# First head pair of an attention block: who makes the normalising products, and when the second pair's squares and sums run

### Which function is being tuned?

```python
x = x + 0.5 * ffn(layernorm(x))
# attention on layernorm(x); 1024 tokens, 16 heads of 64
xn = (x - mu) * rsqrt(var + LN_EPS) * gamma
q, k, v = xn @ w_q, *split(xn @ w_kv)
k, v = concat([null_k, k]), concat([null_v, v])      # two null keys
q = q / max(norm(q), 1e-12) * q_scale                # per token and head
k = k / max(norm(k), 1e-12) * k_scale
sim = q @ k.T * 8 - slope * distance                 # causal
out = softmax(sim) @ v
x = x + out @ w_out
x = x + 0.5 * ffn(layernorm(x))
```

### What does the change do?

For pair 0, VectorE makes the products of all three groups; before, GpSimd made group 2's. GpSimd's squares of pair 1 wait until the three products are made. On GpSimd, NU.0 (the null keys' part) comes first. On VectorE, Cl0.0 and Cl1.0 stand ahead of the others, then ND.0 and Cl2.0, and the sums and limit of pair 1 (RS.1, RM.1) stand behind the third score step of pair 0. What pair 1's inverse square roots (NW.1, on GpSimd) wait for is RM.1, as before.

```diff
 DVE_ORDER = """
-    RS.0 RM.0 RS.1 Cl0.0 RM.1 Cl1.0 Cl2.0 ND.0 SM110.0 SM310.0 SM300.0 SM311.0 SM301.0 SM200.0 SM100.0 SM000.0 SM010.0
+    RS.0 RM.0 Cl0.0 Cl1.0 ND.0 Cl2.0 SM110.0 SM310.0 SM300.0 RS.1 RM.1 SM311.0 SM301.0 SM200.0 SM100.0 SM000.0 SM010.0
 POOL_ORDER = """
-    NM2.0 SQ0.1 SQ1.1 SQ2.1 NU.0 NW.1 NM1.1 NM0.1 SQ0.2 NM2.1 NU.1 SQ2.2 SQ1.2 NA.0 SQ1.3 NW.2 NU.2 TS.0 NM1.2 SQ2.3
+    NU.0 SQ0.1 SQ1.1 SQ2.1 NW.1 NM1.1 NM0.1 SQ0.2 NM2.1 NU.1 SQ2.2 SQ1.2 NA.0 SQ1.3 NW.2 NU.2 TS.0 NM1.2 SQ2.3
...
-        FIRST_BY_DVE = (0, 1)
+        FIRST_BY_DVE = (0, 1, 2)
...
                     if pair:
                         pool.wait_ge(reduced, pair)
+                    if pair == 1:
+                        for d in FIRST_BY_DVE:
+                            pool.wait_ge(normed[d], 1)
                     part = vectors[pair % 2][:, g, :, :, :]
                     nc.gpsimd.tensor_tensor(square[:, g, :, :, :], part, part, ALU.mult).then_inc(squared[g], 1)
```

### Where does the old version spend its time?

One profiled execution on the slowest core, in us unless ns is written; L12 is line 12 of the kernel. 1 busy time (PEld: TensorE's weight loads), 2 busy tenths in 40 slices (PEclk: granted clock), 3 DMA queues, 4 the chain that ended last, 5 costly groups with the idle time before them and its releaser, 6 DMA issues. The chain is left out here.

```text
span 251.9 us, 7389 instructions; the slowest of 8 cores (247.3 to 251.9 us)
## 1 busy us (share of the span) xinstructions
PE 232.9 (92%) x2795; PEld 203.9 (81%) x2795; DVE 188.2 (75%) x525; ACT 157.9 (63%) x409; POOL 99.8 (40%) x263
## 2 busy tenths in 40 slices
PE   6885999899769999999999999999999999978995
PEld 2564997899647979999988989988979889757893
DVE  3784466757699699988879799788989798445443
ACT  2434483366729959948949948948948678322321
POOL 7172629100849565662338148469055001010000
PEclk9999799979999999999999999999999999997999
DMA  7999170000000000000000000000000000000001
GB/s 152 255 307 337 33 246 3 3 1 0 0 4 0 0 4 3 1 4 0 3 3 0 3 0 5 1 3 3 0 3 1 3 0 3 3 1 0 5 3 42
DMA packets 3218, 9.03 MB, mean 36 GB/s; under 512 B 496, under 2 KB 2416, under 8 KB 2800
## 3 DMA queue, kind: packets, MB, share of 16 engines
q1 hardware_dynamic: 3184, 8.58, 11.4%
HBM read 8.31 MB, written 0.26 MB: 34 GB/s over the span
## 5 line engine op out<-in xcount | busy, mean ns | idle before, releaser
L1112 ACT ACTIVATE a_prob<-a_prob,a_neg_max 128x1024 f32<-128x1024 f32 (+3 forms) x64 | 53.2, 836 | 25.9 <-DVE a_neg_max L1232 25.8
L1232 DVE CUSTOM_DVE_ANT_0 a_prob<-a_ring,dist,a_null_min 128x512 f32<-128x512 f32 (+1 forms) x64 | 44.7, 740 | 7.5 <-PE a_ring L970 7.0
L978 PE MATMUL a_ring<-ident,a_prob 128*128 128x128 f32 x320 | 42.9, 275 | 0.0
L996 PE MATMUL a_outT<-a_probT,a_v 128*64 128x128 f32 x640 | 38.9, 275 | 0.0
L996 PEld LDWEIGHTS a_outT<-a_probT,a_v 128*64 128x64 f32 x640 | 34.6, 137 | 4.2 <-issue 3.2
L978 PEld LDWEIGHTS a_ring<-ident,a_prob 128*128 128x128 f32 x320 | 35.5, 140 | 2.9 <-issue 1.7
L1105 ACT COPY a_probT<-a_ring 128x512 f32<-128x512 f32 (+1 forms) x56 | 27.6, 557 | 4.0 <-PE a_ring L978 3.9
L861 POOL TENSOR_TENSOR a_unit<-a_vectors,a_rnorm 128x512 f32<-128x512 f32 x22 | 22.5, 1043 | 17.0 <-DVEq L1285 15.9
L885 POOL TENSOR_TENSOR a_square<-a_vectors 128x512 f32<-128x512 f32 x21 | 22.4, 1083 | 9.4 <-DVE a_probT L1218 4.7
L1027 PE MATMUL a_ring<-wh,a_xh 128*128 128x256 f32 (+2 forms) x72 | 24.2, 336 | 0.0
L1218 DVE COPY a_probT<-a_ring 128x512 f32<-128x512 f32 (+1 forms) x40 | 22.2, 577 | 2.7 <-PE a_ring L978 2.4
(11 more groups left out here) (189 smaller groups left out, 468.2 us busy)
## 6 DMA issues: line engine op xcount, KB each, us to landing
w<-in_W SPq DMA_DIRECT2D x2, 2048.0 KB, 13.5
w_all<-in_w_qkv SPq DMA_DIRECT2D x1, 1728.0 KB, 21.5
x<-in_x SPq DMA_DIRECT2D x2, 256.0 KB, 4.1
wo<-in_w_out SPq DMA_DIRECT2D x1, 512.0 KB, 5.1
wqT<-in_w_qT SPq DMA_DIRECT2D x1, 512.0 KB, 6.4
dist<-in_dist SPq DMA_DIRECT2D x1, 512.0 KB, 8.3
out_x<-x SPq DMA_DIRECT2D x2, 128.0 KB, 1.9
small<-in_small SPq DMA_DIRECT2D x1, 69.5 KB, 3.9
```

The source lines that it names most:

```text
L978: ins = nc.tensor.transpose(bank[:, P * (j % 4):P * (j % 4) + P], prob[t][:, h, P * j:P * j + P], ident[:, :])
L996: ins = nc.tensor.matmul(outT[own[h], P * t:P * t + P], v[pair % 3][:, j, own[h]], probT[t][:, h, P * j:P * j + P], start=(j == 0), stop=( ...
L1112: nc.scalar.activation(p, p, ACT.Exp, bias=neg_max[a][:, t, h:h + 1], scale=-1.0, accum_out=row_sum[a][:, t, h:h + 1]).then_inc(exp_done[t ...
L1232: nc.vector.tensor_tensor_reduce(out=prob[t][:, h, first:end], in0=bank[:, 0:end - first], in1=dist[:, N - wide(t) + first:N - wide(t) + e ...
```

### How fast was the old version?

| what | value |
|---|---|
| time, median of 3 runs | 252.35 us (252.16 to 253.36) |
| the profiled execution | 253.91 us |
| its span on the profiled core | 251.9 us |
| busy in the span | TensorE 92%, VectorE 75%, ScalarE 63%, GpSimd 40% |
| 65 to 68 us: VectorE, GpSimd busy | 1.31 us, 3.00 us |
| 68 to 72 us: TensorE, VectorE busy | 1.51 us, 3.65 us |
| 80 to 90 us: TensorE, ScalarE busy | 10.00 us, 9.31 us |
| one score step on VectorE (SM), mean | 0.740 us |
| first scores of pair 0: matmul starts, VectorE's step starts | 71.54 us, 72.56 us |
| first scores of pair 1: matmul starts | 88.56 us |
| granted TensorE clock, 54 to 200 us | 1.00 |

### What did the forecast say?

No engine was taken as full where the change acts; pair 0 waits for VectorE. Pair 1's delay puts +2.6 us on the path, less a few tenths: 252.35 + 2.3 = 254.6 us, range 251.8 to 255.8 us.

### Faster or slower?

Change in run time: +2.4%.

The changed kernel took 259.38 us (median of 4 runs, 259.12 to 260.94). The kernel before took 252.86 us beside it (median of 4; one disturbed run of 284.35 us is left out of the comparison). The ratio is 1.0241, 95% interval 1.0199 to 1.0284: slower, by about 6.1 us as the ratio has it.

A forecast was written before the change was run, and what follows sets the result against it.

The forecast's parts named there:

- The gain in the first pair: Pair 0's first scores on TensorE would start near 68.2 us, 3.3 us earlier, a gain that ends inside pair 0.
- A product alone: VectorE's product for pair 0 without a busy GpSimd: about 0.65 us, estimated from 0.68 us of a similar operation.
- GpSimd's inverse roots of the second pair: Pair 1's roots would begin near 73.6 us, 2.7 us later; the chain to pair 1's scores had no slack.
- Later idle moments: After pair 1's scores, idle time may take up a few tenths of the +2.6 us, leaving +2.3 us.
- TensorE's new idle stretch: Ahead of pair 1's transposes, TensorE would spend in idling what it gained in pair 0.
- The rival: Pair 1's delay hides behind pair 0's work; VectorE's 1.4 us lead stays, 250.9 us; over 0.5% faster had chance 0.12.

### Why the prediction missed the size, and what costs the time

The measured cause: the order on VectorE that puts the sums of the second head pair (pair 1) behind the third score step of the first (pair 0). It delays GpSimd's inverse roots of pair 1 by 3.0 us, and it opens idle stretches in which TensorE's clock falls, which costs 2.1 to 2.75 us more. Put into the kernel before by itself, that order gave 258.26 us (ratio 1.018); taken out of the changed kernel, with the sums ahead of the score steps, it left 253.91 us (ratio 1.002). The whole change had 259.38 us (1.024).

- *The gain in the first pair would be about 3.3 us and would end inside it.* Right in kind, 2.9 us in size: its first scores started 5.33 us after VectorE's first product instead of 8.26. With the sums ahead of the score steps and everything else kept, that head start remained and the second pair's scores came no earlier all the same (25.24 us after the product on the three cores that lost no clock, 25.28 before).
- *A product alone would take 0.65 us.* Three took 1.98 us, 0.66 each, against 1.52 and 1.58 us beside a busy GpSimd. The Trainium skill's "GPSIMD Engine Reference", section "Key points", says that GpSimd shares its SBUF interfaces with VectorE and contends with its operations that have two SBUF inputs; these rows agree.
- *GpSimd's inverse roots of the second pair would start 2.7 us later and nothing on that chain would take it up.* They started 3.0 us later, and the products, the copy of the query vectors and the transposes behind them each 2.9 to 3.0 us later. This is the first half of the loss. It shows alone when 9 and 14 needless 128x128 products on TensorE fill the two idle stretches: the clock then stayed at 1.00, the second pair's scores came 28.25 to 28.31 us after VectorE's first product on all eight cores (25.28 before), and the kernel took 256.89 us, 1.38% more than before.
- *Later idle moments would take up a few tenths, so 2.3 us in all.* They took up nothing: on core 0, from the second pair's first scores to the last row of matmuls, it was 157.67 us before and 157.66 us after.
- *TensorE's new idle stretch would only spend what it had gained.* This is the step that failed: it put the clock at nothing. I read a clock of 1.00 in the profile before and left the clock out of the sum. The change opens two idle stretches. One is of 2.4 us: a score step waits for banks that VectorE empties only after the sums. The other is of 2.8 us: the transposes wait for the copy. After the first, the clock was at half of full for 10.2 to 10.3 us, on every core, and pair 1's scores came at 30.4 to 31.0 us, another 2.1 to 2.75 us later than with the clock held up. The first stretch I had not foreseen at all; it comes from placing 1.75 us of sums between score steps whose banks TensorE waits for.
- *The rival: the delay is hidden behind pair 0's work, and VectorE's lead of 1.4 us stays, 250.9 us.* It did not come. Even where nothing was delayed, with the sums ahead of the score steps, the kernel was no faster than before (ratio 1.002).
- *Nothing was said of the end of the program.* The last store of the output landed 2.47 to 3.07 us after its issue instead of 1.82 to 1.98 us. With the new VectorE order alone it took 1.83 to 1.85 us, and in the runs with three products on VectorE and waiting squares 2.47 us or more, whatever the order. So this part belongs to that half of the change; why the store takes longer is not shown.

Sum of what the traces show: 3.0 us of delayed roots, 2.1 to 2.75 us of slow clock and 0.5 to 1.2 us of the last store, 5.6 to 7.0 us. The ratio says 5.0 to 7.2 us (0.0199 and 0.0284 of 253 us). The prediction had 2.3 us; what it lacked is above all the clock.

### What carries over to other kernels?

A small step that starts a long chain on another engine (here 1.9 us of sums and limit ahead of 5.3 us of roots and 2 us of products) belongs as early as its inputs allow, even at the cost of work that looks more urgent: pair 0's scores 2.9 us earlier were worth nothing, the chain 3.0 us later cost all of it. When a change opens idle stretches on TensorE, price the clock too: look at the granted clock on all cores of the profile before, not only on the one shown. And where idle cannot be avoided, needless products can hold the clock, and they pay if they end before the next real step is ready: 9 and 14 of them in the two idle stretches (2.3 and 3.4 us) gave back 1.0%; 17 and 26 (4.1 and 6.1 us) also held the clock at 1.00 and gave back nothing (259.43 us), because TensorE's next steps had to wait for them.

### What was not expected of the hardware?

The same program keeps or loses the clock by core. With the sums ahead of the score steps, three cores passed an idle stretch at full clock and had pair 1's scores 25.24 us after VectorE's first product; five lost the clock behind the same stretch and had them at 26.77 to 26.79 us. In the kernel before, cores 1 and 5 have them at 26.3 us instead of 25.3, and both show stretches at 0.50 (core 1 from 68 to 71 us, core 5 from 70 to 73 us); the profiled core 7 shows none there. Rows of core 5 before (stretch, busy us of TensorE, its weight loads, VectorE, ScalarE and GpSimd, granted clock, DMA share, GB/s):

```profile
66.00:68.00 2.00, 0.50 (x3) 0.18 (x1) 2.00 (x2) 1.64 (x8) 0.22 (x1) 1.00 0.01 4
68.00:70.00 2.00, 1.01 (x8) 0.94 (x10) 1.62 (x6) 0.00 (x0) 0.94 (x5) 0.98 0.04 8
70.00:71.00 1.00, 1.00 (x8) 0.86 (x6) 0.81 (x2) 0.15 (x1) 0.64 (x3) 0.50 0.00 0
```

TensorE had 0.50 us of work in the 2 us from 66 us on and 1.01 us in the next two, and the clock fell at 70 us. Core 7 had a wait of 2.49 us at the same place of its program and kept the clock. A fall does not always cost: cores 2 and 6 of the kernel before were at 0.50 from 64 to 67.5 us, while pair 0 waited for VectorE, and had pair 1's scores at 25.3 us like the cores that kept the clock. So one profiled core does not tell what an idle stretch costs, and the median of a kernel holds some of each.
